# The last chunk's tail moved from ahead of the first expert tiles to among them

### Which function is being tuned?

```python
x = L0_attn_a_hidden_states                        # (1, 2048, 256)
x = x + _L0_attn_a_ref(_layernorm(x), Wq, Wk, Wv, Wa, Wb, Wg, Wo, conv_q, conv_k, conv_v, rms_w)
x = x + _L0_ffn_ref(_layernorm(x), gate_up_proj, down_proj, router_w)
x = x + _L0_attn_b_ref(_layernorm(x), Wq, Wkv, Wk, Wv, Wo)
x = x + _L0_ffn_ref(_layernorm(x), gate_up_proj, down_proj, router_w)

# the end of the recurrence, for each head of 64 channels
rms = jax.lax.rsqrt(jnp.mean(jnp.square(out), axis=-1, keepdims=True) + EPS)
o = out * rms * rms_w * jax.nn.silu(g)
return o.reshape(B, T, VALUE_DIM) @ Wo

# the experts
logits = h @ router_w.T
vals, idx = lax.top_k(jax.nn.softmax(logits), 2)
vals = vals / vals.sum(axis=-1, keepdims=True)
# for each expert e: y += combine[:, e] * (silu(h @ gate_e.T) * (h @ up_e.T)) @ down_e.T
```

### What was edited?

The recurrence's five programs are no longer a block of their own: `recurrence` returns them as functions, and the first experts' block begins each engine's program with them. The clearing of the early semaphores and the barrier come after that block. Chunk 2's norm goes ahead of chunk 3's rotation; after chunk 3's scans VectorE routes group 2 and makes the first table. What is left of chunk 3's tail is in the class `Late`: it goes in two halves of 256 tokens, all through one half bank `psZ`, into the steps of the tile loop. Group 3's choice moves to step 7, its ranks to step 8 and its scatters to after send-backs 9 to 12, two each (they were one each after send-backs 3 to 10). The lead of the attention (weights, pads) begins at 13 instead of 12. In the second experts both additions of the results are on VectorE, and the reads and stores at the end are five pieces (4, 4, 4, 2 and 2 blocks of 128 tokens) instead of four.

```diff
-        recurrence(...)
-        nc.clear_and_free_semaphores(early_sems)
-        nc.all_engine_barrier()
+        first = recurrence(...)
...
-        experts(nc, m, *common, ffn_sems, ident, last=False, lead=lead)
+        experts(nc, m, *common, ffn_sems, ident, last=False, lead=lead, first=first)
+        nc.clear_and_free_semaphores(early_sems)
+        nc.all_engine_barrier()
         periods()
...
+        class Late:
...
+            def squares(self, pe):
+                pe.wait_ge(m.route, routed(0, LAST - 1, COPIED))
+                for g in range(GT):
+                    pe.wait_ge(sq_ready, now(LAST, g + 1, GT))
+                    for i in range(TPC):
+                        mm = pe.matmul(psZ[:, i * HA:(i + 1) * HA], sq[:, g, i * P:(i + 1) * P], headsum[:, g // 2, 0:HA],
+                                       start=g == 0 and i == 0, stop=g == GT - 1, skip_group_check=True)
+                mm.then_inc(ss_ready, 1)
+            def spread(self, pe, p):
+                pe.wait_ge(rms_ready, now(LAST, p + 1, NRMS))
+                if p == 1:
+                    pe.wait_ge(tl.x_new, now(LAST))
...
+            def project_out(self, pe, p):
+                pe.wait_ge(o2_ready, now(LAST, p + 1, NOUT))
...
+            def power(self, pool, p):
+                mine = slice(2 * p, 2 * p + 2)
+                pool.wait_ge(tl.mv_ready, now(LAST, 2 * p + 2, TPC))
...
+            def added(self, dve, p):
+                b = LAST * TPC + 2 * p
+                rows = x[:, b * D:(b + 2) * D]
+                dve.wait_ge(tl.y_ready, now(LAST) + p)
+                dve.tensor_tensor(rows, psZ, rows, ALU.add).then_inc(tl.x_new, 1)
...
+            def normed(self, dve, p):
+                dve.wait_ge(tl.rstd_ready, now(LAST) + p)
...
 # GpSimd, recurrence
+                tail_pool(pool, tl, LAST - 1)
+                for g in (1, 2):
+                    for i, c in SENDS:
+                        pool_scatter(pool, m, xn, 0, g, i, c)
...
 # VectorE, recurrence, last iteration
+                    if final:
+                        tail_stats_dve(dve, tl, it, add=True)
+                    taps(it + 1, TAPS - 1)
+                    if final:
+                        tail_xn_dve(dve, tl, it)
...
+                    scans(it + 1)
+                    if final:
+                        group = Routing(dve, m, 0, it)
+                        group.take(psZ)
...
+                        group.payload(xn)
+                        table = Table(dve, m, 0, 0)
+                        table.tiles()
+                        table.experts()
+                        table.rows()
...
 # experts
-    SEND_AT = 3
-    LEAD_FROM = 12
+    SEND_STEPS = range(3, 3 + len(SENDS)) if last else (9, 9, 10, 10, 11, 11, 12, 12)
+    CHOICE_AT, RANKS_AT = (-1, 1) if last else (7, 8)
+    LEAD_FROM = 13
...
-        psG, psH, psY = bank[0], bank[1], bank[2]
+        psG, psH, psY = bank[1], bank[0], bank[2]
...
+        READS = ((0, 4), (4, 4), (8, 4), (12, 2), (14, 2))
...
 # GpSimd, experts
+                if not last:
+                    first["pool"](pool)
+                    late.deviations(pool, 0)
+                    late.deviations(pool, 1)
                 for j in range(G):
                     send_back(j)
-                    if 0 <= j - SEND_AT < len(SENDS):
-                        pool_scatter(pool, m, xn, turn, g3, *SENDS[j - SEND_AT])
+                    if not last and j in (1, 2):
+                        late.power(pool, j - 1)
+                    for n, at in enumerate(SEND_STEPS):
+                        if at == j:
+                            pool_scatter(pool, m, xn, turn, g3, *SENDS[n])
...
 # TensorE, experts
+                def in_step(s):
+                    if s == 3:
+                        late.project_out(pe, 0)
+                    if s == 4:
+                        late.project_out(pe, 1)
+                    if s in (5, 6):
+                        late.transposed(pe, s - 5)
+                    if s == 7:
+                        late.logits(pe)
+                def after_step(s):
+                    if s == 1:
+                        late.squares(pe)
+                    if s in (2, 3):
+                        late.spread(pe, s - 2)
...
                     if 0 <= s - 1 < G:
                         hid_transposed(s - 1)
+                    if not last:
+                        in_step(s)
                     if s + 1 < G:
                         x_transposed(s + 1)
                     if 0 <= s - 2 < G:
                         down(s - 2)
+                    if not last:
+                        after_step(s)
...
 # VectorE, experts
+                def in_step(s):
+                    if s in (3, 4):
+                        late.added(dve, s - 3)
+                    if s in (4, 5):
+                        late.normed(dve, s - 4)
+                def after_step(s):
+                    if s in (2, 3):
+                        late.outputs(dve, s - 2)
```

More of the change, by code:

```diff
@@ L306, in recurrence, with wait_scanned, wait_gates_out, wait_used @@
         SENT_AHEAD = 6
-        LAST_AHEAD = 4
         LOGITS = slice(2 * NE * TPC, 3 * NE * TPC)
         NRMS = UNITS
-        with nc.Block() as block:
-            @block.sync
-            def _(sp):
+        LAST = NCH - 1
+        psZ = bank[3][:, 1]
+        pair = 2 * P
+        class Late:
+            def wait_scanned(self, eng):
+                eng.wait_ge(scan_done, now(LAST, GT, GT))
+            def wait_gates_out(self, eng):
+                eng.wait_ge(vg_out, now(LAST, NVG, NVG))
+            def wait_used(self, eng):
+                eng.wait_ge(tl.y_ready, now(LAST) + 1)
+            def squares(self, pe):
[10 more added lines that the diff above has]
+                    pe.wait_ge(tl.x_new, now(LAST))
+                for u, heads in enumerate(((0, 1, 2, 3), (4, 5, 4, 5))):
+                    for i in range(2):
+                        for j, h in enumerate(heads):
+                            c = (2 * p + i) * HA + h
+                            mm = pe.matmul(psZ[32 * j:32 * (j + 1), u * pair + i * P:u * pair + (i + 1) * P],
+                                           rms[:, c:c + 1].broadcast_to([P, 32]), ident[:],
+                                           start=True, stop=True, skip_group_check=True)
+                mm.then_inc(rb_ready, 1)
+            def project_out(self, pe, p):
+                pe.wait_ge(o2_ready, now(LAST, p + 1, NOUT))
+                for i in range(2):
+                    for g in range(GT):
+                        mm = pe.matmul(psZ[:, i * D:(i + 1) * D], sq[:, g, (2 * p + i) * P:(2 * p + i + 1) * P], wof[:, g],
+                                       start=g == 0, stop=g == GT - 1)
+                mm.then_inc(tl.y_ready, 1)
+            def transposed(self, pe, p):
+                pe.wait_ge(tl.xn_ready, now(LAST, 2 * p + 2, TPC))
+                if p == 0:
+                    pe.wait_ge(tl.x_new, now(LAST) + 1)
+                else:
+                    pe.wait_ge(tl.xh_ready, now(LAST))
+                for k in range(KD):
+                    for i in range(2):
+                        mm = pe.transpose(psZ[:, k * pair + i * P:k * pair + (i + 1) * P],
+                                          xn[:, LAST * TPC + 2 * p + i, k * P:(k + 1) * P], ident[:])
+                mm.then_inc(tl.xT_ready, 1)
+            def logits(self, pe):
+                pe.wait_ge(tl.xh_ready, now(LAST) + 1)
+                pe_logits(pe, m, xTf, LAST, psZ)
+            def rows_out(self, act, p):
+                act.wait_ge(tl.xT_ready, now(LAST) + p)
+                act.activation(xTf[:, :, LAST % 2, p * pair:(p + 1) * pair], psZ.rearrange("p (k c) -> p k c", k=KD), ACT.Copy)\
+                   .then_inc(tl.xh_ready, 1)
+            def deviations(self, pool, p):
+                pool.wait_ge(ms_ready, now(LAST))
+                mine = slice(p * 2 * HA, (p + 1) * 2 * HA)
+                pool.tensor_tensor(rms[:, mine], ms[:, mine], minus_half[:, 0:2 * HA], ALU.pow).then_inc(rms_ready, 1)
+            def power(self, pool, p):
+                mine = slice(2 * p, 2 * p + 2)
+                pool.wait_ge(tl.mv_ready, now(LAST, 2 * p + 2, TPC))
+                pool.tensor_scalar(vareps[:, mine], meanvar[:, mine, 1], EPS, None, ALU.add).then_inc(tl.vareps_ready, 1)
+                pool.wait_ge(tl.vareps_ready, now(LAST) + p)
+                pool.tensor_tensor(rstd[:, mine], vareps[:, mine], minus_half[:, 0:2], ALU.pow).then_inc(tl.rstd_ready, 1)
+            def outputs(self, dve, p):
+                dve.wait_ge(rb_ready, now(LAST, p + 1, NRMS))
+                dve.wait_ge(gated, now(LAST, GT, GT))
+                cols = slice(p * pair, (p + 1) * pair)
+                dve.tensor_tensor(sq[:, 0:2, cols], gate[:, 0:2, cols], psZ[:, 0:pair].unsqueeze(1).broadcast_to([P, 2, pair]), ALU.mult)
```

(144 more changed lines are left out.)

171 lines of the change are left out of this document (79 added, 92 removed).

### What does the profiler show before the change?

One profiled execution on the slowest core, in us unless ns is written; L12 is line 12 of the kernel. 1 busy time (PEld: TensorE's weight loads), 2 busy tenths in 40 slices (PEclk: granted clock), 3 DMA queues, 4 the chain that ended last, 5 costly groups with the idle time before them and its releaser, 6 DMA issues. The chain is left out here.

```text
span 752.2 us, 14779 instructions
## 1 busy us (share of the span) xinstructions
PE 612.2 (81%) x4827; PEld 476.3 (63%) x4827; DVE 467.8 (62%) x1226; ACT 296.6 (39%) x567; POOL 341.8 (45%) x400
## 2 busy tenths in 40 slices
PE   1889998995739999964568999999988858999960
PEld 0657787774526767743447778777776636777740
DVE  6994868969535644456366666777788555644423
ACT  1272635152103444443234545545445423444430
POOL 4214050633441667755241434434656771653435
PEclk9988999897568999996657999999999867999995
DMA  8599700132012453326445134314410652443329
GB/s 277 184 352 352 218 0 1 46 86 81 15 59 74 147 173 95 100 81 226 63 85 85 36 54 86 59 30 87 93 40 25 161 212 67 146 132 100 99 84 312
DMA packets 68319, 86.94 MB, mean 116 GB/s; under 512 B 8910, under 2 KB 62803, under 8 KB 67381
## 3 DMA queue, kind: packets, MB, share of 16 engines
q1 hardware_dynamic: 61428, 67.80, 33.8%
q0 software_dynamic: 6816, 18.19, 6.8%
HBM read 35.13 MB, written 39.06 MB: 99 GB/s over the span
## 5 line engine op out<-in xcount | busy, mean ns | idle before, releaser
L1320 POOL DMA_INDIRECT back<-f_yout,f_target x78 | 76.7, 983 | 104.4 <-ACT f_yout L1427 93.6
L1362 PE MATMUL bank<-f_wgu,f_xt 128*128 x312 | 108.6, 470 | 3.3 <-ACT f_xt L1412 3.3
L1209 POOL DMA_INDIRECT xs<-xn,f_slots x64 | 64.9, 1014 | 59.0 <-ACT xn L1200 43.1
L1467 DVE TENSOR_TENSOR f_hid<-f_act_g,bank 128x176 f32<-128x176 f32 x78 | 26.4, 338 | 95.7 <-ACT f_act_g L1419 95.5
L1384 PE MATMUL bank<-f_wd,f_hT 88*128 x312 | 80.2, 380 | 0.0
L2096 POOL TENSOR_SCALAR_AFFINE_SELECT b_prob<-b_prob 128x512 f32<-128x512 f32 x60 | 38.2, 637 | 91.9 <-ACT b_prob L2340 91.6
L2340 ACT ACTIVATE b_prob<-bank 128x1024 f32<-128x1024 f32 x60 | 61.4, 1024 | 44.0 <-PE bank L2176 43.6
L1362 PEld LDWEIGHTS bank<-f_wgu,f_xt 128*128 128x128 f32 x312 | 57.1, 192 | 29.4 <-issue 7.1
L2409 DVE COPY_PREDICATED bank<-b_later,bank 128x512 f32<-128x512 int32 x60 | 41.6, 694 | 30.8 <-PE bank L2146 27.2
L1384 PEld LDWEIGHTS bank<-f_wd,f_hT 88*128 88x128 f32 x312 | 53.1, 190 | 4.8 <-issue 0.3
L1427 ACT ACTIVATE f_yout<-bank,f_share 128x256 f32<-128x256 f32 x78 | 36.9, 473 | 38.8 <-PE bank L1384 37.8
(11 more groups left out here) (313 smaller groups left out, 1479.1 us busy)
## 6 DMA issues: line engine op xcount, KB each, us to landing
xs<-xTf SPq DMA_DIRECT2D x8, 2176.0 KB, 19.3
f_xin<-xs SPq DMA_DIRECT2D x78, 136.0 KB, 2.1
f_wgu<-in_wgu SPq DMA_DIRECT2D x4, 1408.0 KB, 14.3
f_wgu<-back SPq DMA_DIRECT2D x16, 256.0 KB, 5.3
b_KS<-b_kh SPq DMA_DIRECT2D x32, 128.0 KB, 4.1
b_QS<-b_qh SPq DMA_DIRECT2D x32, 128.0 KB, 3.8
f_back<-back SPq DMA_DIRECT2D x8, 512.0 KB, 7.4
f_wd<-in_wd SPq DMA_DIRECT2D x4, 968.0 KB
```

The source lines that it names most:

```text
L1209: pool.indirect_dma_start(m.xs, bass.IndirectOffsetOnAxis(m.slots[:, g, c, i:i + 1], 0), xn[:, g * TPC + i], None)\
L1320: pool.indirect_dma_start(m.back, bass.IndirectOffsetOnAxis(target[:, g % AR:g % AR + 1], 0), yout[:, g % YB], None, bounds_check=2 * 2 * ...
L1362: mm = pe.matmul(psG[:, g % 2, 0:2 * FH], xt[:, g % 2, k * P:(k + 1) * P], m.gu[:, k, bass.ds(e, 2 * FH)], start=k == 0, stop=k == KD - 1)
```

### How long did it take before?

| | |
|---|---|
| time, median of 3 runs | 762.51 us (759.86 to 770.87) |
| profiled execution, its own time | 753.94 us |
| its span | 752.2 us |
| busy PE / DVE / ACT / POOL | 612.2 / 467.8 / 296.6 / 341.8 us |
| mean granted clock of TensorE | 0.886 |
| reads of `back` at the end (L1293), 8 of 512 KB | 7.4 us to landing |
| stores of `out_dram` at the end (L1310), 4 of 512 KB | 4.6 us to landing |

### What was expected?

The prediction took latency to bound the kernel where the change acts, and TensorE from tile 3 on. Terms: -17.5 + 13 + 3 + 9 + 3 - 3 = +7.5 us; likeliest 768 us, range 753 to 779.

### What happened to the run time?

The edit cost 1.3% of the run time.

| | before | changed |
|---|---|---|
| time, median of 25 runs | 762.08 us (756.40 to 770.87) | 775.36 us (764.05 to 784.06) |
| ratio, 95% interval | | 1.0134 (1.0106 to 1.0162) |
| profiled execution's span | 752.2 us | 774.8 us |
| mean granted clock in it | 0.886 | 0.870 |

The change made the kernel slower. The ratio counts only runs within 1.5% of the fastest of their kernel (21 of 25 before, 13 of 25 changed) and is worth 10.2 us of 762.08; the medians of all runs differ by 13.3 us, the two profiled spans by 22.6 us.

A forecast was written before the change was run, and what follows sets the result against it.

The forecast's parts named there:

- The first tile 17.5 us earlier: Ahead of the tile loop: routing group 2 straight after chunk 3's scans brings the first tile to about 211 us, 17.5 us earlier.
- The moved work costs 13 us, waits in its chain 3 us: Among the first experts' tiles: moved tail work costs about 13 us on full TensorE; its chain through one PSUM half adds 3 us.
- 9 us lost at tile 17: At tile 17: group 3's later scatters put its gate about 29 us after tile 9's, against 20 us; 9 us lost.
- 3 us for barrier and pads: Ahead of the attention: the barrier and the later memsets of the pads cost 3 us.
- 3 us back at the end: At the kernel's end: the smaller last store returns about 3 us.

The follow-up runs named there:

- four variants of the changed kernel: Changed kernel with early scatters (768.77 us), early scatters and late attention weights (770.80 us), TensorE kept busy (773.60 us), TensorE busy plus early scatters (769.78 us).
- the second profile of the changed kernel: Profile of a repeat run of the changed kernel, unaltered: 772.30 us, ratio 1.0141 to the kernel before.

### Why the prediction came out as it did

The forecast was 768 us, slower by 6 us, in a range of 753 to 779 us; its terms add up to +7.5 us, which is 770 us, and for the 2 us less it gave no term. Measured were 775.36 us and a ratio of 1.0134 (1.0106 to 1.0162), about 10 us. The direction was right, and so was the frame: an earlier first tile, paid for by the moved work and by a new wait. One step had the wrong mechanism, and other terms were mis-sized. The main cause of the slowdown is in two parts. The moved tail cost about what the earlier first tile saved (14.5 against 15.4 us in one profile, 20.4 against 17.8 us in the other), and on top of that TensorE waited for late scatters ahead of tile 17, which cost 10.1 and 10.4 us.

**The first tile 17.5 us earlier.** Right in one profile and 2 us too much in the other: its transpose came 17.8 and 15.4 us earlier, its gate matmul likewise, and in the profiles of four variants of the changed kernel the gate came 13.2 to 16.3 us earlier. The chain of the last chunk's tail and the barrier are no longer ahead of it.

**The moved work costs 13 us, waits in its chain 3 us.** The first part was near, the second was the wrong mechanism. From the gate of tile 0 to that of tile 9, where the tail now runs, the changed kernel took 20.4 us longer in one profile and 14.5 us in the other. The chain hardly waits: between 205 and 345 us TensorE's only waits besides the loads of tiles 0 and 17 are 1.7 us for the copies of tiles, as in the kernel before, and 1.1 us for the choice of group 3's experts. What the forecast left out is the clock: it halved rows that it had read at half clock, as if they would run at full clock among the tiles. But TensorE, with the tail gone, stood idle for 18 us ahead of the first tile and started at a granted clock of 0.50, and in one profile it was still there 16 us later: squares took 5.13 us, as in the kernel before at half clock, and a gate 2.71 us instead of 1.35. With TensorE kept busy by unused matmuls the clock was 1.00 there and the stretch took 36.9 us instead of 44.1; less nine tiles of 2.49 us the work alone is then 14.5 us, close to the 13. The Trainium skill says of this clock, in TensorE: Matmul & The Clock Gate, section Part 1: The HAM clock gate, that "the default state is throttled, and activity releases the throttle", and that the ramp varies from run to run; a granted clock of 0.87 in one run and 0.54 in another, in the same 20 us of the same instructions, agrees. That the forecast's 16 us lie between the two measured costs is in part luck: its 3 us stood for waits that did not occur, where a cost of the clock should have stood.

**9 us lost at tile 17.** Right: 10.1 and 10.4 us more between the gates of tiles 9 and 17. Tile 17 is the first that needs rows of the last chunk. GpSimd issues one indirect DMA in 1.27 us, and a tile takes 2.49 us, so a send-back and two scatters behind it (3.8 us) don't fit into a tile, and the load of tile 17 needs all eight scatters. Put alone into the kernel before, that order of scatters made the stretch 30.7 instead of 21.2 us and the kernel slower by a ratio of 1.0108 (1.0025 to 1.0192), 769.72 against 763.81 us. So this wait is enough to make the kernel slower by most of what was measured. Taking it out again did not give as much back: with the scatters after send-backs 7 and 8 and the attention's weights loaded later, the stretch fell from 31.6 to 22.6 us and TensorE's wait from 9.5 to 1.6 us, but the time fell by 1.5 us at the medians, which the runs can't tell from nothing, and by an estimated 4 us at equal mean clock. Part of the difference is the clock that the profiled run was granted; the rest stays open.

**3 us for barrier and pads.** Mis-sized: the last send-back stood 1.7 us further from the last gate (8.0 instead of 6.3 us), because a memset now falls between the last ones, and the early attention ran 1.9 and 1.5 us later behind tile 38. The whole attention took 5.8 and 8.6 us longer in the two profiles; the rest came where the granted clock fell within it, 3.9 us in both at the same place. The forecast had no term for that, and whether it belongs to the change is open.

**3 us back at the end.** Mis-sized: from the last gate to the end it is 1.0 and 1.6 us less. Both additions are now on one engine, and the stores of the larger pieces take 7.3 us to landing instead of 4.6 us; neither was tried alone.

So the plan itself, a tail hidden among tiles, returned almost nothing even without the wait: an engine that is full in the tile loop took 14 to 20 us for the work, and 15 to 18 us had been saved ahead of it.

### What carries over to other kernels?

Work that is moved from an idle stretch to one where its engine is full is not hidden, only moved: first ask for idle time of that engine in the new place. When several small transfers of one issuing engine gate a later load, count its issues (here 1.27 us each) against the time until that load is due, beside the traffic it issues anyway. And when profiles of single runs differ by more than the medians do, compare stretch by stretch, and beside the granted clock.

### What did the runs show of the hardware?

The time of one and the same kernel followed its mean granted clock closely: the kernel before took 756.70 us at 0.884 and 770.73 us at 0.855 in one set of runs. From the first gate of the second experts to their last, eight profiles give only two sizes: 96.0 to 96.2 us at a mean granted clock of 0.98, and 99.7 to 100.2 us at 0.93 or 0.94.

The clock at the start of a busy stretch is not set by the idle time ahead of it alone. After the same 18 us of idle TensorE it rose between 216 and 220 us in the second profile of the changed kernel, whose first transpose is at 213.16 us, and at about 228 us in the first, where that is at 210.78 us. With filler matmuls up to 1.7 and 1.9 us ahead of the first tile, that tile's gate took 1.45 us in one profile and 2.71 us in the other.

And the clock fell without an idle stretch ahead of it. In the attention of the changed kernel TensorE was busy for 18.93 of the 20 us from 500 to 520 us at 1.00 and waited for nothing longer than 0.4 us up to 526 us, and in the 20 us from 520 us on, busy for 19.60, it was granted 0.74; the same windows of the kernel before show 1.00 twice, with 19.12 and 18.83 us busy.
